# Moving the second head's exponentials on ScalarE from a gate slot of the second half to an output slot of the first

## The chip, the cores and the metric

One core of a Trainium2 chip runs the kernel. The metric is the device time of one execution in microseconds, median over the runs. The core has five engines with a queue of instructions each, executed in order: TensorE (PE in the profile; PEld its weight loads), ScalarE (ACT), VectorE (DVE), GpSimd (POOL) and SyncE (SP, which issues DMAs). They meet through semaphores.

## The reference, cut to what matters

Eight images of 512 channels by 32 x 32 tokens pass through a group norm, a selective-scan layer with two heads, a residual, a second group norm and a 1 x 1 convolution. The scan's recurrence, for each head, with `dt` from a softplus and eight states:

```python
dA = jnp.exp(dt[:, :, None, :] * A[None, :, :, None])
dB = dt[:, :, None, :] * Bt
def step(h, inp):
    dA_t, dB_t, x_t, C_t = inp
    h = dA_t[:, :, None, :] * h + dB_t[:, :, None, :] * x_t[..., None]
    y_t = jnp.einsum('bhds,bhs->bhd', h, C_t)
    return (h, y_t)
...
y = y * jax.nn.silu(gate) + res
return jax.nn.silu(jnp.einsum('oc,bchw->bohw', out_proj_w, y) + out_proj_b[None, :, None, None])
```

`gate` and `res` are themselves Silu outputs of an input projection. Tokens are sorted by a permutation of each head ahead of the scan and sorted back behind it.

## The kernel before, in words

The scan is done in chunks of 32 tokens. Within a chunk the recurrence becomes products with exp(cumulated dt times A), the tile `decay` (128 partitions x 8 states x 256); across chunks it is a small matrix of links. `decay` is one buffer that both heads use in turn.

Three images are in flight. `run` walks through steps i: image i (called a) is projected and scattered into scan order, image i - 1 (b) is scanned, image i - 2 (c) gets its gate, residual, output projection and last convolution. In the texts here "batch n" is the step in which image n is b. A step has four stages, the same on each engine: `front` (input projection and short convolution of a), `mix` (scan of b woven into gate and output of c), `tail` (statistics, dbc product of a, transposes) and `fin` (last convolution of c, splitting of the next image). Steps 3 to 6 are one hardware loop, the others are written out. Every engine has its own order of work, fixed at build time by these functions.

`mixer` (L462) builds `mix`. It goes over two halves n of the tokens (512 each) with eight slots each. Slots 0 to 3 are gate slots, one for each 128 channels: TensorE writes the gate product (L628 to L630, twelve f16 matmuls in a split product), transposes the scan output of c out of `yg` (L793), and computes the residual product. ScalarE reads out the gate (Silu, L1036), applies a second Silu in place (L1039) and reads out the residual (L1044). VectorE multiplies (L1496) and adds (L1499) to `u` (which shares the buffer `u_xs`). Slots 4 to 7 are output slots: TensorE multiplies the four `u` tiles by `out_w` (L804, f32, eight matmul records a slot), ScalarE reads out with Silu (L1055), VectorE adds to x (L1507) and takes statistics (L1509). The three products of a gate slot and those of the output slots pass through three PSUM banks (`c_ps`) in turn; a product waits until its bank was read out.

The scan of b is woven in by `STEP_AT`: in slots 1 to 4 of half n, ahead of the slot's own work, each engine calls `scan_step` for head n with steps 0 to 3, and in slot 6 (`LAST_SLOT`) of the first half step 4 (`LAST_STEP`), the scan output of head 0. The second head's output follows in `tail`. For images 0, 1 and 7 (`shifted`) the first half's slots are two later, since there part of the preparation runs in the slots.

Steps, by engine: in step 0 ScalarE computes the eight exponentials of `decay` for the head (L996) after a wait for VectorE's last use of the buffer (`s_mul`); VectorE waits for them and computes `w_end` (L1436) and `v_in` (L1440); GpSimd spreads both (L1658). In step 1 VectorE builds the links (L1450) and multiplies `decay` by C (L1423) and by dt (L1457). In step 2 TensorE sums states (L738, L746), VectorE sums over states (L1462, the last use of `decay`) and applies a mask (L1466, into `wide`), ScalarE copies out of PSUM (L1008, L1016). Step 3 applies the links (L756 to L758, L1021). Step 4 is the scan output: TensorE's L775 and L776, and VectorE's L1479. For head 0 alone, ScalarE's step 0 also has one Exp over `v_in` (L990) and two over the links (L1002).

Silu and Exp need different tables of ScalarE, and a table load (`ACT_TABLE_LOAD`) stands ahead of each change of function. Behind `mix`, GpSimd scatters the rows of a (L1687) once the group norm's factor is computed, SP loads them in scan order (L581), stores results and loads x (L587).

ScalarE's part of step 0, the wait and the exponentials:

```python
after(act, s_mul, hb * MUL)
for s in range(S):
    nc.scalar.activation(decay[:, s, :], dsum[:, h, :], ACT.Exp, scale=a_row[:, h, s:s + 1]).then_inc(s_dec, 1)
```

Of the kernel before, what the change touches and what calls it, by code (L numbers as in the profile page):

```python
# [116 lines left out]
def build(nc, t):  # L117
    with ExitStack() as ctx:
# [9 lines left out]
        def after(eng, semaphore, value):  # L128

            if not (isinstance(value, int) and value <= 0):  # L130
                eng.wait_ge(semaphore, value)
# [277 lines left out]
        def p_scan(b):  # L409

            return 1 + P_NORM + P_NORM * (b + 1) + P_USES * b
# [13 lines left out]
        STEP_AT = {1: 0, 2: 1, 3: 2, 4: 3}  # L425
        LAST_STEP, LAST_SLOT = 4, 6

        def run(eng, prologue, front, mix, tail, fin):

            def step(i, a0, a, b, c):
                at, bt, ct = (i if a else None), (i - 1 if b else None), (i - 2 if c else None)
                if isinstance(i, int) and i == 1:

                    front(1, None, None)
                    mix(2, 0, None)
                    tail(2, None, 0, None)
                    fin(2, 1, 0, None)
                    return
                front(at, bt, ct)  # L440
                mix(i + 1 if a0 else None, bt, ct)
                tail(i + 1 if a0 else None, at, bt, ct)
                fin(i + 1 if a0 else None, at, bt, ct)
            prologue()
            step(0, True, True, False, False)
            step(1, True, True, True, False)
            step(2, True, True, True, True)
            with eng.Fori(3, NB - 1) as i:
                step(i, True, True, True, True)
            step(NB - 1, False, True, True, True)  # L450
            step(NB, False, False, True, True)
            step(NB + 1, False, False, False, True)

        def alone(b):

            return isinstance(b, int) and b in (0, NB - 1)

        def shifted(b):

            return isinstance(b, int) and b in (0, 1, NB - 1)  # L460

        def mixer(scan_step, mixing, late, fill, stats=None):  # L462

            def mix(a0, b, c):
                for n in range(NN):
                    shift = 2 if shifted(b) and n == 0 else 0
                    for slot in range(2 * KT):
                        if b is not None:
                            if shift and slot in (1, 2):
                                late(b, slot - 1)  # L470
                            if slot - shift in STEP_AT:
                                scan_step(b, n, STEP_AT[slot - shift])
                            elif slot == (2 * KT - 1 if shift else LAST_SLOT) and (n == 0 or alone(b)):
                                scan_step(b, n, LAST_STEP)
                        if isinstance(b, int) and b == 0:
                            fill(n, slot)
                        if c is not None:
                            mixing(c, n, slot)
                        if stats and a0 is not None and n == NN - 1 and slot >= KT:
                            stats(a0, slot - KT)  # L480
            return mix

        def last_batch(b):
            return isinstance(b, int) and b == NB - 1
# [128 lines left out]
        def _(pe):  # L613
# [265 lines left out]
            def fin(a0, a, b, c):  # L879
                if c is not None:  # L880
                    for m in range(EARLY if last_batch(b) else KT):
                        for n in range(NN):
                            last_conv(c, m, n)

            run(pe, prologue, front, mixer(scan_step, mixing, late, fill), tail, fin)

        @block.scalar
        def _(act):
# [95 lines left out]
            def scan_step(b, h, step):  # L985
                hb = b * NH + h
                if step == 0:
                    if h == 0:
                        act.wait_ge(s_vsc, b + 1)
                        nc.scalar.activation(v_in[:, :, :, :], v_in[:, :, :, :], ACT.Exp).then_inc(s_vexp, 1)  # L990
                        act.wait_ge(p_out, p_scan(b) + P_D + 1)
                    if h == 0:
                        act.wait_ge(a_ready, (b + 1) * A_USES + (A_DBCT if not last_batch(b) else 0))
# [3 lines that stand above are left out]
                    if h == 0:  # L997
                        after(act, s_link, hb * 3)
                        act.wait_ge(p_ready, p_scan(b) + P_L + 1)
                        w = NH * NCH  # L1000
                        for hh in range(NH):
                            ins = nc.scalar.activation(link[:, hh, :, :], p_ps[:, 0:NJ * w].rearrange("p (j h c) -> p h j c", j=NJ, h=NH)[:, hh, :, :],  # L1002
                                                       ACT.Exp, scale=a_col[:, hh:hh + 1])
                        ins.then_inc(p_out, 1)
                elif step == 2:
                    after(act, b_ready, (hb - 1) * B_USES + B_H + 1)
                    act.wait_ge(b_ready, hb * B_USES + B_SUM + 1)
                    nc.scalar.activation(s_sb[:, :, :].rearrange("p j d -> p (j d)"), b_ps[B_SUM % B_BANKS][:, :],  # L1008
                                         ACT.Copy).then_inc(b_out[B_SUM % B_BANKS], 1)
                    after(act, b_ready, hb * B_USES)  # L1010
                    if isinstance(b, int) and hb == 0:
                        act.wait_ge(s_vzero, 1)
                    act.wait_ge(b_ready, hb * B_USES + B_VT + 1)
                    for gg in range(GJ):
                        own = slice(gg * Q, (gg + 1) * Q)
                        ins = nc.scalar.activation(vt[:, :, :].rearrange("p (j g) t -> p g j t", j=NJ)[own, gg, :, :],  # L1016
                                                   b_ps[B_VT % B_BANKS][own, 0:NJ * P].rearrange("p (j t) -> p j t", j=NJ), ACT.Copy)
                    ins.then_inc(b_out[B_VT % B_BANKS], 1)
                elif step == 3:
                    act.wait_ge(b_ready, hb * B_USES + B_H + 1)  # L1020
                    nc.scalar.activation(h_sb[:, :, :].rearrange("p j d -> p (j d)"), b_ps[B_H % B_BANKS][:, :],  # L1021
                                         ACT.Copy).then_inc(b_out[B_H % B_BANKS], 1)
# [103 lines left out]
            def fin(a0, a, b, c):  # L1126
                part = 0
                for m in range(KT):
                    for n in range(NN):
# [3 lines left out]
                        if c is not None and m < (EARLY if last_batch(b) else KT):  # L1133
# [3 lines left out]
                            if second_last(b) and n == 0:  # L1137
                                normalise(b, m)

            run(act, prologue, front, mixer(scan_step, mixing, late, fill), tail, fin)  # L1140

        @block.vector
        def _(dve):
# [423 lines left out]
            def prologue():  # L1568
# [18 lines left out]
                for kt in range(KT):  # L1587
                    split_xa(0, kt)

            run(dve, prologue, front, mixer(scan_step, mixing, late, fill, norm_stats), tail, fin)  # L1590

# [179 lines left out]
```

## Time and profile before

| what | value |
| --- | --- |
| median of 3 runs | 1446.54 us (1444.3 to 1447.42) |
| profiled execution, its own time | 1445.72 us |
| its span in the profile | 1443.9 us |
| TensorE busy | 1238.7 us, 86% |
| VectorE busy | 811.7 us, 56% |
| ScalarE busy | 714.6 us, 49% |
| GpSimd busy | 429.2 us, 30% |

The span runs from the first to the last instruction of the profile; the execution's own time has some work around it. Rows of the timeline give start and duration in microseconds, engine, line, operation, tile written and tiles read, the count of merged instructions, and in brackets the engine's idle time just before, with what ended it.
### The profile page before, as it was taken

What the parts mean: (1) busy time and instruction counts of PE and PEld (TensorE: products, weight loads), DVE (VectorE), ACT (ScalarE), POOL (GpSimd) and SP (SyncE); (2) the same over time, 40 slices, a digit from 0 to 9 for tenths busy, and PEclk for the clock granted to TensorE, in tenths of its full rate; (3) what the DMA queues carried; (4) which work ended last, traced back from release to release, by engine and by line L of the source; (5) the groups of instructions that cost most, each with busy time, mean ns of one, the idle gap of its engine ahead of it and who ended that gap; (6) DMA issues with size and microseconds to landing.
All of it is one profiled execution on the core that took longest, in us unless ns stands there. A gap on an engine that the chain in (4) does not pass through costs nothing.

```text
span 1443.9 us, 16076 instructions
## 1 busy us (share of the span) xinstructions
PE 1238.7 (86%) x5453; PEld 631.5 (44%) x5453; DVE 811.7 (56%) x1193; ACT 714.6 (49%) x977; POOL 429.2 (30%) x451
## 2 busy tenths in 40 slices
PE   1775648899999989998999998999999988897997
PEld 0342423455345454545345454545445444452443
DVE  5855665556565747655564756556573643564333
ACT  3353525444673476455573376355663465325334
POOL 0051625303612073203712083204711171105200
PEclk9976759999999999999999999999999998997998
DMA  6117333200833047200842047201831063301102
GB/s 245 71 44 228 98 123 110 59 30 24 272 97 84 1 144 245 58 29 27 277 106 64 0 164 223 70 17 65 292 71 48 8 232 101 77 30 59 30 1 87
DMA packets 83168, 144.81 MB, mean 100 GB/s; under 512 B 25504, under 2 KB 58288, under 8 KB 80944
## 3 DMA queue, kind: packets, MB, share of 16 engines
q1 hardware_dynamic: 69392, 109.46, 24.0%
q0 software_dynamic: 12288, 34.68, 7.4%
q8 instruction: 27, 0.44, 0.1%
q10 hardware_dynamic: 1440, 0.05, 0.1%
q14 instruction: 21, 0.17, 0.0%
HBM read 92.19 MB, written 51.98 MB: 100 GB/s over the span
## 4 chain that ended last, share of the span: by engine, by line
PE 38%; issue 18%; DVE 14%; ACT 12%; POOL 10%; DMA 6%; SPq 1%; ACTq 0%; DVEq 0%; POOLq 0%
PE c_ps L804 12%; POOL rows L1687 6%; PE c_ps L628 5%; PE c_ps L630 5%; PE c_ps L629 5%; DMA x<-in_x 4%; ACT decay L996 2%; DVE decay L1423 2%; DVE d_rhs L1462 2%; POOL yg L1628 2%; PE a_ps L628 2%; PE a_ps L629 2%; PE a_ps L630 2%; PE b_ps L775 2%; PE b_ps L776 1%
## 5 line engine op out<-in xcount | busy, mean ns | idle before, releaser
L804 PE MATMUL c_ps<-u_xs,out_w 128*128 128x512 f32 x512 | 228.7, 598 | 4.6 <-ACT gr L1036 3.7
L628 PE MATMUL c_ps<-xn,in_w 128*128 128x512 f16 x448 | 172.2, 384 | 22.7 <-ACT gr L1036 21.3
L629 PE MATMUL c_ps<-xn,in_w 128*128 128x512 f16 x448 | 171.5, 383 | 0.0
L630 PE MATMUL c_ps<-xn,in_w 128*128 128x512 f16 x448 | 171.5, 383 | 0.0
L1687 POOL DMA_INDIRECT rows<-rows_sb,idx_a x128 | 151.8, 1186 | 33.5 <-issue 28.8
L1055 ACT ACTIVATE gr<-c_ps,out_b 128x512 f32<-128x512 f32 x64 | 44.0, 687 | 237.8 <-PE c_ps L804 237.8
L1628 POOL DMA_INDIRECT yg<-y_rows,idx_c x128 | 148.1, 1157 | 37.8 <-issue 36.8
L804 PEld LDWEIGHTS c_ps<-u_xs,out_w 128*128 128x128 f32 x512 | 96.7, 191 | 120.5 <-issue 104.9
L628 PE MATMUL a_ps<-decay,in_w 128*128 128x512 f16 x256 | 103.3, 404 | 31.8 <-ACT u_xs L974 16.7
L1607 POOL TENSOR_TENSOR rs<-gv,cst 128x4 f32<-128x4 f32 (+1 forms) x11 | 15.0, 1361 | 371.7 <-DVE gv L1289 371.7
L1658 POOL TENSOR_TENSOR w_own<-w_end,cst 128x256 f32<-128x256 f32 x16 | 9.9, 621 | 375.6 <-DVE w_end L1436 375.6
L629 PE MATMUL a_ps<-wide,in_w 128*128 128x512 f16 x256 | 103.1, 403 | 0.0
L630 PE MATMUL a_ps<-decay,in_w 128*128 128x512 f16 x256 | 102.9, 402 | 0.0
L1496 DVE TENSOR_TENSOR u_xs<-c_ps,gr 128x512 f32<-128x512 f32 x64 | 44.1, 689 | 103.0 <-ACT gr L1039 91.2
L775 PE MATMUL b_ps<-xp,wide 128*128 128x256 f32 x256 | 83.9, 412 | 12.4 <-DVE wide L1466 12.4
L1507 DVE TENSOR_TENSOR x<-x,gr 128x512 f32<-128x512 f32 x56 | 38.7, 692 | 99.2 <-ACT gr L1055 99.2
L1044 ACT ACTIVATE gr<-c_ps,in_b,w_back 128x512 f32<-128x512 f32 x64 | 49.5, 774 | 83.6 <-PE c_ps L630 83.6
L628 PE MATMUL c_ps<-xn,last_w 128*128 128x512 f16 x224 | 85.9, 383 | 4.5 <-DVE xn L1540 4.5
L1036 ACT ACTIVATE gr<-c_ps,in_b,w_back 128x512 f32<-128x512 f32 x64 | 49.7, 776 | 76.8 <-PE c_ps L630 76.6
L629 PE MATMUL c_ps<-xn,last_w 128*128 128x512 f16 x224 | 85.7, 383 | 0.0
L630 PE MATMUL c_ps<-xn,last_w 128*128 128x512 f16 x224 | 85.7, 382 | 0.0
L776 PE MATMUL b_ps<-h_sb,vt 128*128 128x256 f32 x256 | 82.1, 404 | 0.0
(214 smaller groups left out, 2345.2 us busy)
## 6 DMA issues: line engine op xcount, KB each, us to landing
xp<-rows SPq DMA_DIRECT2D x16, 1092.0 KB, 7.4
xa<-in_x SPq DMA_DIRECT2D x8, 2048.0 KB, 9.7
y_rows<-xp SPq DMA_DIRECT2D x16, 1024.0 KB, 4.6
x<-in_x SPq DMA_DIRECT2D x28, 512.0 KB, 4.9
rows_sb<-c_rows SPq DMA_DIRECT2D x56, 256.0 KB, 4.6
out<-x SPq DMA_DIRECT2D x28, 512.0 KB, 3.0
xn<-in_in_w SPq DMA_DIRECT2D x1, 2048.0 KB, 7.8
rows<-rows_sb,idx_a POOLq DMA_INDIRECT x128, 3.1
```

The source lines that it names most:

```text
L628: nc.tensor.matmul(out, w[:, 0, kt, cols], hi[kt], start=kt == 0, stop=False)
L629: nc.tensor.matmul(out, w[:, 0, kt, cols], lo[kt], start=False, stop=False)
L630: mm = nc.tensor.matmul(out, w[:, 1, kt, cols], hi[kt], start=False, stop=kt == KT - 1)
L775: nc.tensor.matmul(yp, m_blk[:, g, :, :].rearrange("p c q -> p (c q)"), xp[:, h, g, 0:DH], start=True, stop=False)
L776: mm = nc.tensor.matmul(yp, vt[:, g, :], h_sb[:, g // GJ, :], start=False, stop=True)
L804: mm = nc.tensor.matmul(c_ps[c_bank(c, use)][:, :], out_w[:, kt, m * P:(m + 1) * P], u[:, kt, :], start=kt == 0, stop=kt == KT - 1)
L1036: nc.scalar.activation(gt[:, m % 2, :], c_ps[c_bank(c, use)][:, :], ACT.Silu, bias=in_b[:, 2 * KT + m:2 * KT + m + 1], scale=w_back[:, 1:2 ...
L1044: nc.scalar.activation(rt[:, m % 2, :], c_ps[c_bank(c, use)][:, :], ACT.Silu, bias=in_b[:, KT + m:KT + m + 1], scale=w_back[:, 1:2]).then_ ...
L1055: nc.scalar.activation(rt[:, m % 2, :], c_ps[c_bank(c, use)][:, :], ACT.Silu, bias=out_b[:, m:m + 1]).then_inc(c_out[c_bank(c, use)], 1)
L1496: V.tensor_tensor(u[:, m, :], c_ps[c_bank(c, use)][:, :], gt[:, m % 2, :], ALU.mult).then_inc(c_out[c_bank(c, use)], 1)
L1628: nc.gpsimd.indirect_dma_start(out=yg[:, gg, h * DH:(h + 1) * DH], out_offset=None, in_=t["y_rows"][:, :], in_offset=bass.IndirectOffsetOn ...
L1687: nc.gpsimd.indirect_dma_start(out=t["rows"][:, :], out_offset=bass.IndirectOffsetOnAxis(ap=idx_a[:, h * G + g:h * G + g + 1], axis=0), in ...
```

## The change

`mixer` gets a flag `exps_early`, and ScalarE alone sets it. In steps whose b is not shifted (images 2 to 6), ScalarE calls `scan_step(b, 1, 0)`, the second head's exponentials, in slot 6 of the first half ahead of that slot's read-out, and leaves out the same call in slot 1 of the second half. The orders of the other engines, the waits, the buffers and all instructions stay as they are.

```diff
-        def mixer(scan_step, mixing, late, fill, stats=None):
+        def mixer(scan_step, mixing, late, fill, stats=None, exps_early=False):
...
                             if shift and slot in (1, 2):
                                 late(b, slot - 1)
-                            if slot - shift in STEP_AT:
+                            early = exps_early and not shifted(b)
+                            if early and n == 0 and slot == LAST_SLOT:
+                                scan_step(b, 1, 0)
+                            if slot - shift in STEP_AT and not (early and n == 1 and STEP_AT[slot] == 0):
                                 scan_step(b, n, STEP_AT[slot - shift])
...
-            run(act, prologue, front, mixer(scan_step, mixing, late, fill), tail, fin)
+            run(act, prologue, front, mixer(scan_step, mixing, late, fill, exps_early=True), tail, fin)
```

## Rows read from the trace of the kernel before

**Rows 1.** Page, parts 1 and 4: busy time by engine, the chain that ended last

```profile
PE 1238.7 (86%) x5453; PEld 631.5 (44%) x5453; DVE 811.7 (56%) x1193; ACT 714.6 (49%) x977; POOL 429.2 (30%) x451
PE 38%; issue 18%; DVE 14%; ACT 12%; POOL 10%; DMA 6%; SPq 1%; ACTq 0%; DVEq 0%; POOLq 0%
```

**Rows 2.** Groups by line, ScalarE: shapes, count, busy us, mean ns, idle before

```profile
L990 ACT ACTIVATE v_in<-v_in 128x128 f32<-128x128 f32 x8 | 2.5, 310 | 2.1 <-DVE v_in L1409 2.0
```

**Rows 3.** Timeline, ScalarE, batch 3, second half: start us, us, engine line, idle before

```profile
625.89 1.28 ACT L996 ACT_TABLE_LOAD   x1
627.19 3.30 ACT L996 ACTIVATE decay<-dsum,a_row 128x256 f32<-128x256 f32 x8
630.50 1.28 ACT L1036 ACT_TABLE_LOAD   x1
631.80 0.78 ACT L1036 ACTIVATE gr<-c_ps,in_b,w_back 128x512 f32<-128x512 f32 x1
```

**Rows 4.** Timeline, TensorE, batch 3, second half

```profile
621.87 0.60 PE L793 MATMUL c_ps<-cst,yg 128*128 128x128 f32 x4
...
627.49 0.60 PE L793 MATMUL c_ps<-cst,yg 128*128 128x128 f32 x4
...
632.63 0.39 PE L628 MATMUL c_ps<-xn,in_w 128*128 128x512 f16 x1 [1.96 <-ACT gr L1036]
...
636.92 0.60 PE L793 MATMUL c_ps<-cst,yg 128*128 128x128 f32 x4
...
648.23 13.90 PE L804 MATMUL c_ps<-u_xs,out_w 128*128 128x512 f32 x32
```

**Rows 5.** Windows, batch 3: busy us of PE, PEld, DVE, ACT, POOL; PEclk; DMA

```profile
633.00:637.00 4.00, 4.00 (x13) 1.50 (x11) 3.54 (x6) 0.91 (x2) 0.00 (x0) 0.57 0.00 0
```

**Rows 6.** Timeline, VectorE, batch 3: end of the first head, then the second

```profile
594.62 3.69 DVE L1462 TENSOR_REDUCE d_rhs<-decay 128x256 f32<-128x2048 f32 x1
...
625.98 0.69 DVE L1499 TENSOR_TENSOR u_xs<-u_xs,gr 128x512 f32<-128x512 f32 x1 [1.75 <-ACT gr L1044]
630.52 0.26 DVE L1436 TENSOR_TENSOR w_end<-decay,dtb 128x64 f32<-128x64 f32 x1 [3.84 <-ACT decay L996]
...
634.15 0.69 DVE L1499 TENSOR_TENSOR u_xs<-u_xs,gr 128x512 f32<-128x512 f32 x1 [0.19 <-DVE u_xs L1496]
...
648.66 0.69 DVE L1499 TENSOR_TENSOR u_xs<-u_xs,gr 128x512 f32<-128x512 f32 x1 [0.19 <-DVE u_xs L1496]
```

**Rows 7.** Timeline, ScalarE, batch 3, first half: the second and third output read-out

```profile
605.71 0.69 ACT L1055 ACTIVATE gr<-c_ps,out_b 128x512 f32<-128x512 f32 x1 [2.75 <-PE c_ps L804]
616.05 0.69 ACT L1055 ACTIVATE gr<-c_ps,out_b 128x512 f32<-128x512 f32 x1 [9.65 <-PE c_ps L804]
```

**Rows 8.** Timeline, TensorE, batch 2, second half, then batch 6, second half

```profile
473.66 0.39 PE L628 MATMUL c_ps<-xn,in_w 128*128 128x512 f16 x1 [1.96 <-ACT gr L1036]
476.26 0.60 PE L793 MATMUL c_ps<-cst,yg 128*128 128x128 f32 x4
...
487.66 14.30 PE L804 MATMUL c_ps<-u_xs,out_w 128*128 128x512 f32 x32
1115.43 0.39 PE L628 MATMUL c_ps<-xn,in_w 128*128 128x512 f16 x1 [2.02 <-ACT gr L1036]
...
1129.38 14.09 PE L804 MATMUL c_ps<-u_xs,out_w 128*128 128x512 f32 x32
```

**Rows 9.** Chain of waits, after batch 3's second half: start us, us, what

```profile
671.84 1.08 POOL rows L1687
...
698.09 4.71 DMA rows<-rows_sb,idx_a
...
705.37 10.75 DMA x<-in_x
```

**Rows 10.** Windows of 4 us at half clock: the first and the last in batches 2 to 6

```profile
396.00:400.00 4.00, 4.00 (x11) 1.37 (x9) 3.93 (x5) 3.94 (x6) 3.51 (x4) 0.50 0.79 258
...
1040.00:1044.00 4.00, 4.00 (x14) 1.57 (x13) 3.90 (x5) 3.94 (x5) 3.80 (x3) 0.65 0.97 356
```

## The prediction

> **What bounds the kernel now.** I read the page first: TensorE is busy for 86% of the span and heads the chain that ended last with 38%, ScalarE for 49% [rows 1]. So a shorter ScalarE is worth nothing in itself; only what ScalarE makes TensorE (or the chain behind it) wait for counts. The 16 exponentials of a batch stand in two blocks of eight, one for each head. The second head's block is what this change moves, so I looked at the second half of one whole batch on three engines, in the timeline. I take batch 3, and say below where the others differ.
>
> The reader should see this in ScalarE's rows: after the read-out of gate slot 0 comes a load of the Exp table (1.28 us), eight exponentials (3.30), a load of the Silu table (1.28), and only then the read-out of slot 1's gate, at 631.80 [rows 3]. The block is 5.86 us of pure delay. TensorE has three banks for this product, and a slot uses all three (gate, transposes, residual), so the gate of slot 2 needs the bank that slot 1's gate sits in. It waits for that read-out, by the trace 1.96 us idle [rows 4]. In full: from one slot's transposes to the next slot's are 621.87 to 627.49, 5.62 us; a gate product takes 2.60 (473.66 to 476.26 in batch 2 [rows 8]), so from transposes to the next gate are 5.62 - 2.60 = 3.02. Here they are 627.49 to 632.63, 5.14 [rows 4]. The stall is 2.12 us. Batch 6's idle row reads 2.02 in place of 1.96 [rows 8], so 2.18 there.
>
> VectorE is held by the same block: its w_end of the second head waits 3.84 us for the exponentials, and the end of slot 1 (second L1499) comes at 634.15 [rows 6]. From there a long run of VectorE work (links, times C, times dt, sum, mask) leads without a gap to the last u of the half at 648.66, and the output projection's last K step needs that u. So behind the removed wait a second one stands ready: in batch 2 the 32 matmuls of the output projection take 14.30 us, in batch 3 13.90 [rows 4, 8]. The 0.40 more is the wait for that u.
>
> What lies behind the half in the chain of waits? GpSimd's scatters from 671.84 on, their landing at 698.09, loads of x from 705.37 [rows 9], then the next batch. Each is released by the one ahead of it, the first of them by the statistics over the finished x. There is one chain around the batch, and the second half lies on it.
>
> **What changes.** Only ScalarE's order, and only for batches 2 to 6: 0, 1 and 7 count as shifted and keep theirs. No engine gets more or less work: eight exponentials and two table loads move from gate slot 1 of the second half to output slot 6 of the first, ahead of that slot's read-out. The block issues no DMA, and no queue of SP or GpSimd is touched. On ScalarE's own queue it passes four things that used to go first: the read-outs of slots 6 and 7, and the gate and residual read-outs of slot 0.
>
> *Where it goes.* Between the second and the third output read-out ScalarE idles 9.65 us (605.71 + 0.69 to 616.05) [rows 7], since TensorE computes the first head's scan output there. The block runs from 606.40 to 606.40 + 5.86 = 612.26. Ahead of it stands one new wait, for VectorE's sum over the first head's decay (they share the buffer): that ends at 594.62 + 3.69 = 598.31 [rows 6], 8 us early. Queued behind that wait is slot 6's read-out, and for that wait VectorE's addition to x and, by way of the bank, the transposes of slot 0. Cost in the first half: 0. The cover is those 9.65 us; without it the block would cost up to its 5.86 us a batch.
>
> *The Silu load* may go off at once, or only when slot 6's product is ready; no row shows this order, so I bound it. At 0 it is hidden. At 1.28 the read-out ends at 616.05 + 1.28 + 0.69 = 618.02, and its bank is wanted at 621.87 [rows 4], so the sum loses nothing either way. Nearer is 0: ScalarE idled 2.0 us for VectorE ahead of the v_in exponential and not ahead of its load [rows 2], so a load has gone out ahead of such a wait.
>
> *What goes from TensorE's path.* The stall: 2.12 us in batches 2 to 5, 2.18 in batch 6. In batch 3 also a stretch at half clock: after the stall the granted clock is 0.57 from 633 to 637, which is mostly the 1.2 GHz level [rows 5], and the gate product takes 632.63 to 636.92, 4.29 us [rows 4], against 2.60: another 1.69. And the wait at the output projection's last u, if VectorE gains enough: 0.40 in batch 2 (14.30 - 13.90), 0.19 in batch 6 (14.09 - 13.90) [rows 4, 8]; batches 4 and 5 have the same idle row of 1.96 as batch 2, and I take them as equal to it.
>
> *Does VectorE gain enough?* Its slot 0 ended at 625.98 in this half; with ScalarE free, slot 1 follows one slot later, at 625.98 + 5.62 = 631.60 in place of 634.15, so 2.55 earlier [rows 6]. With the same work in between, the last u is there at 648.66 + 0.69 - 2.55 = 646.80. TensorE's output projection moves from 648.23 to 648.23 - 3.81 = 644.42, and its fourth K step comes after six matmuls of 13.90 / 32 = 0.434, at 647.03. VectorE is ahead by 0.2 us. That is the next thing to be late, with next to nothing to spare; I count the wait as gone.
>
> *Sum.* Batch 3: 2.12 + 1.69 = 3.81. Batches 2, 4 and 5: 2.12 + 0.40 = 2.52 each, 7.56. Batch 6: 2.18 + 0.19 = 2.37. Together 13.7 us off the profiled span of 1443.9, so 1430.2. That execution took 1445.72, 1.8 more than its span, and the median of the runs is 0.8 above that: 1430.2 + 1.8 + 0.8 = **1432.8 us**.
>
> *The clock, row and rule.* The five stalls are alike, and only batch 3's is followed by half clock, which I count at 1.69. The Trainium skill ("TensorE: Matmul & The Clock Gate", Part 1, "What's actually happening") says that the gate follows how busy the engine has been lately, and that its watching runs free of the kernel. By that rule the 1.69 belongs to no stall in particular and may turn up elsewhere when everything moves; the sum would be 12.0 and the time 1434.5.
>
> **Rivals.**
>
> *Half clock lands on other work.* From batch 2 to 6 I count nine such stretches, from 396 to 1044 [rows 10], mostly after a wait in the tail or in the front, in other places from batch to batch. A shift of 2.5 us a batch deals them anew. If each of the five batches got one more on its bound stretch: 5 x 1.69 = 8.4 back, 1441.2. For it: they don't repeat in the same place. Against: a wait ahead of matmuls is removed and none is added. The skill's free-running watch, above, speaks for it.
>
> *The chain behind gives it back.* If the scatters or the loads of x [rows 9] started when something other than the finished x lets them, the 13.7 us would become a longer wait there: 1446.5, no change. For it: they take over 30 us of the batch. Against: the rows follow one another from release to release, and nothing in the transfers is due before.
>
> *Slower: the block holds the read-out of slot 6.* Its place is the wait for VectorE's sum. Block and read-out together are 5.86 + 0.69 = 6.55 us and have to be done at 621.87, so nothing is lost while the block starts by 615.3. Each us later stalls the transposes of slot 0 by one, in five batches; from 615.3 + 13.7 / 5 = 618.0 on, the loss exceeds the gain. Starting at 619.5, say, it would lose 1.5 net per batch: 1454. Against: the sum ends at 598.3 [rows 6] and ScalarE is free at 606.4 [rows 7], over 11 us from that point.
>
> **How the numbers follow.** The forecast gets 0.84, half clock elsewhere 0.08, the chain 0.05, slower 0.03. About 0.2%, 2.9 us, is what a measurement here can tell from no change (the three runs span 3.1 us). The first two cases are faster by more: 0.92; the third is the same: 0.05; the last slower: 0.03. For the range, three of the half-clock stretches fewer or more: 3 x 1.69 = 5.1 around 1432.8, so 1427.7 to 1437.9, which also takes in 12.0 for the sum, both ends of the Silu load, and a last u that is late by up to 1 us in each batch. Rounded, **1427.5 to 1438**.
>
> **What would show it.** Right: in batches 2 to 6 the block of loads and exponentials stands in the gap ahead of the third output read-out; TensorE's row at slot 2's gate of the second half has no idle; w_end waits for nothing; the output projection's 32 matmuls take near 13.9 us; the distance between batches falls by 2.4 to 2.6 us, once by 3.8. Wrong: ScalarE's read-out of slot 6 comes later than TensorE's product by more than the 0.2 us of now and transposes wait; a wait of TensorE on VectorE appears in slots 2 to 4; the half-clock stretches are more; or TensorE's half is shorter and the wait ahead of the scatters or for x longer by as much.

## The result and the profile after

| | before | after |
| --- | --- | --- |
| median of the runs | 1446.04 us (4 runs, 1444.3 to 1447.42) | 1428.13 us (4 runs, 1425.22 to 1430.77) |
| ratio | | 0.9879, 95% interval 0.9861 to 0.9897 |
| profiled execution, its span | 1443.9 us | 1428.9 us |

The change is faster, by 17.9 us in the medians and by 15.0 us between the two profiled spans; 1432.8 was forecast, with 1427.5 to 1438. All lines of the code stand three lower in the kernel after (L996 is now L999, and so on).

ScalarE's timeline after, batch 3, from the second output read-out of the first half to the second half's slot 1:

```profile
602.91 0.69 ACT L1058 ACTIVATE gr<-c_ps,out_b 128x512 f32<-128x512 f32 x1 [2.75 <-PE c_ps L807]
603.62 1.28 ACT L999 ACT_TABLE_LOAD   x1
604.91 3.30 ACT L999 ACTIVATE decay<-dsum,a_row 128x256 f32<-128x256 f32 x8
608.23 1.28 ACT L1058 ACT_TABLE_LOAD   x1
613.25 0.69 ACT L1058 ACTIVATE gr<-c_ps,out_b 128x512 f32<-128x512 f32 x1 [3.74 <-PE c_ps L807]
...
624.89 0.78 ACT L1039 ACTIVATE gr<-c_ps,in_b,w_back 128x512 f32<-128x512 f32 x1 [1.81 <-PE c_ps L633]
```

The block stands in the old 9.65 us gap [rows 7] and ends at 609.51. ScalarE still waits 3.74 us for the product behind it. Slot 1's gate is read out as soon as TensorE has it; nothing stands in between, where there had been 5.86 us [rows 3].

TensorE's timeline after, batch 3, second half (transposes of slots 0, 1, 2 and 3, output projection, dbc product):

```profile
619.08 0.60 PE L796 MATMUL c_ps<-cst,yg 128*128 128x128 f32 x4
...
624.69 0.60 PE L796 MATMUL c_ps<-cst,yg 128*128 128x128 f32 x4
...
630.31 0.60 PE L796 MATMUL c_ps<-cst,yg 128*128 128x128 f32 x4
...
637.30 0.60 PE L796 MATMUL c_ps<-cst,yg 128*128 128x128 f32 x4
...
641.62 13.92 PE L807 MATMUL c_ps<-u_xs,out_w 128*128 128x512 f32 x32
655.47 3.63 PE L819 MATMUL a_ps<-xf,dbc_w 128*34 128x512 f32 x16
```

Slots 0, 1 and 2 now follow one another by 5.61 and 5.62 us. Before, slot 2's transposes came 9.43 us behind slot 1's (627.49 to 636.92 [rows 4]). The output projection takes 13.92.

VectorE's timeline after, batch 3: end of slot 0, the second head's w_end, end of slot 1, last u of the half:

```profile
623.18 0.69 DVE L1502 TENSOR_TENSOR u_xs<-u_xs,gr 128x512 f32<-128x512 f32 x1 [1.74 <-ACT gr L1047]
623.79 0.26 DVE L1439 TENSOR_TENSOR w_end<-decay,dtb 128x64 f32<-128x64 f32 x1
...
628.80 0.69 DVE L1502 TENSOR_TENSOR u_xs<-u_xs,gr 128x512 f32<-128x512 f32 x1 [1.75 <-ACT gr L1047]
...
643.37 0.69 DVE L1502 TENSOR_TENSOR u_xs<-u_xs,gr 128x512 f32<-128x512 f32 x1 [0.19 <-DVE u_xs L1499]
```

w_end waits for nothing (before, 3.84 us [rows 6]), and slot 1 ends 5.62 us behind slot 0, as was worked out.

To compare whole batches I take two marks of TensorE's timeline: the first head's state sums (L738, after L741), and the dbc product behind the second half (L816, after L819). In microseconds:

| batch | marks before | marks after | less | to the next batch's sums: before | after |
| --- | --- | --- | --- | --- | --- |
| 2 | 70.88 | 68.25 | 2.63 | 88.10 | 88.81 |
| 3 | 72.07 | 68.27 | 3.80 | 90.55 | 89.63 |
| 4 | 70.85 | 68.25 | 2.60 | 89.28 | 88.96 |
| 5 | 70.88 | 68.25 | 2.63 | 89.33 | 90.92 |
| 6 | 70.45 | 68.03 | 2.42 | | |

Between the marks 14.08 us went, in the five batches that changed. All else gave 15.0 - 14.1 = 0.9, and that is what three larger parts leave: the four distances between the batches cost 1.1 in all, the stretch ahead of batch 2's sums gave 0.9 (431.02 to 430.14), and all that lies behind batch 6's dbc product gave 1.1 (300.50 to 299.42). The change touches neither of the last two.

### The profile page after: what moved, and what is told of

It is laid out like the page before. It is cut to its first block, busy times and chain, and to the rows that moved or that the text cites. A ratio compares the mean times of both kernels' runs of the same rounds, so it can differ in the third digit from the quotient of the medians.

```text
span 1428.9 us, 16076 instructions
## 1 busy us (share of the span) xinstructions
PE 1236.8 (87%) x5453; PEld 632.4 (44%) x5453; DVE 807.6 (57%) x1193; ACT 714.6 (50%) x977; POOL 430.5 (30%) x451
## 4 chain that ended last, share of the span: by engine, by line
PE 42%; issue 17%; POOL 13%; DVE 11%; ACT 9%; DMA 7%; SPq 1%; ACTq 0%; DVEq 0%; POOLq 0%
PE c_ps L807 12%; POOL rows L1690 7%; PE c_ps L631 6%; PE c_ps L633 6%; PE c_ps L632 6%; DMA x<-in_x 4%; POOL yg L1631 3%; POOL gate_p L1688 2%; PE b_ps L778 2%; PE b_ps L779 2%; PE a_ps L631 1%; DMA rows<-rows_sb,idx_a 1%; ACT decay L999 1%; PE a_ps L632 1%; PE a_ps L633 1%
## 5 line engine op out<-in xcount | busy, mean ns | idle before, releaser
L1039 ACT ACTIVATE gr<-c_ps,in_b,w_back 128x512 f32<-128x512 f32 x64 | 49.6, 776 | 85.3 <-PE c_ps L633 85.1
L1126 ACT ACTIVATE gr<-c_ps,last_b,w_back 128x512 f32<-128x512 f32 x64 | 49.7, 776 | 62.3 <-PE c_ps L633 62.3
```

The source lines that it names most:

```text
L1039: nc.scalar.activation(gt[:, m % 2, :], c_ps[c_bank(c, use)][:, :], ACT.Silu, bias=in_b[:, 2 * KT + m:2 * KT + m + 1], scale=w_back[:, 1:2 ...
L1126: nc.scalar.activation(quarter[mn % 4], c_ps[c_bank(c, use)][:, :], ACT.Identity, bias=last_b[:, m:m + 1], scale=w_back[:, 2:3]).then_inc( ...
```

## The experiments

Every kernel is the changed one with the edit shown. The marks are read from its profile.

**The same kernel again**, in two further sets of runs.

> The changed kernel unaltered, to see how far its time goes from run to run. Theory (the ordering is fixed, what differs between runs is where the half-clock stretches fall): within batches 2 to 6 the distance from the first head's state sums (L741) to the dbc product (L819) is 68.0 to 68.3 us again in each, in any run; runs differ by 2 to 6 us, and the granted clock over the span is higher in the faster ones. Rival (something in the moved block differs from run to run): that distance differs from the first profile by 0.5 us or more in some batch without a half-clock stretch in it.

Measured: 1429.25 against 1444.13, ratio 0.9897 (0.9877 to 0.9916). The marks are 68.01 to 68.29 us apart in the five batches. The six runs go from 1426.1 to 1432.29.

> The changed kernel unaltered on the chip of these runs, to compare with them: 1424 to 1431.

Measured: 1430.79 against 1444.06, ratio 0.9888 (0.9868 to 0.9908), runs from 1426.1 to 1431.32; marks 68.04 to 68.28. So in three profiled executions nothing in the changed stretch differs; the differences lie between the batches and at the two ends. Granted clock and time go together only loosely: in the second of these sets the four runs near 1431 had 0.933 or 0.934, the two near 1426 had 0.941 and 0.937; in the first the fastest had 0.937 and a run at 1429.61 had 0.938. The expectation that faster runs have the higher clock held for the ends and not run by run.

**The block left out.**

```diff
-                    for s in range(S):
+                    if skip_exps:
+                        nc.scalar.activation(decay[:, 0, 0:1], dsum[:, h, 0:1], ACT.Copy).then_inc(s_dec, S)
+                    for s in range(0 if skip_exps else S):
```

> In batches 2 to 6 the second head's eight exponentials and their two table loads are left out; one copy of a single column per partition stands in their place in output slot 6 of the first half and raises the semaphore by eight. Theory (in its new place the block is wholly hidden): the same time as the changed kernel, within 2 us, and 68.0 to 68.3 us from the first head's state sums to the dbc product. Rival (the new place still costs something, and the gain is only the difference of two costs): faster than the changed kernel by over 3 us.

Measured: 1430.89, ratio 0.9909 (0.9889 to 0.9929), beside 0.9897 of the changed kernel in the same set. Marks 68.03 to 68.28. ScalarE's timeline, batch 3:

```profile
605.16 0.19 ACT L999 ACTIVATE decay<-dsum 128x1 f32<-128x1 f32 x1
614.92 0.69 ACT L1060 ACTIVATE gr<-c_ps,out_b 128x512 f32<-128x512 f32 x1 [9.56 <-PE c_ps L807]
```

The gap is open again at 9.56 us, and no time comes of it. In its new place the block costs nothing.

**One output slot later.**

```diff
-                            if early and n == 0 and slot == LAST_SLOT:
+                            if early and n == 0 and slot == LAST_SLOT + 1:
```

> The block one output slot later, ahead of slot 7's read-out. Theory (the place matters: slot 6 has the 9.65 us gap of the scan output, slot 7 only 2.75): the block ends 5.86 us after slot 6's read-out, so slot 7's comes 3.1 us late and the residual product of gate slot 0 waits for its bank, 1.0 to 1.2 us a batch; the gain falls by 5 to 6 us in all, to about 1434 where the changed kernel takes 1428. Rival (all that matters is that the block has left gate slot 1): the same as the changed kernel within 2 us.

Measured: 1437.07, ratio 0.9951 (0.9931 to 0.997), 7.8 us above the changed kernel in the medians. The marks are 69.18 to 69.38 apart, 1.1 more in each batch. ScalarE's timeline, batch 3:

```profile
612.22 0.69 ACT L1058 ACTIVATE gr<-c_ps,out_b 128x512 f32<-128x512 f32 x1 [9.65 <-PE c_ps L807]
612.93 1.28 ACT L999 ACT_TABLE_LOAD   x1
614.22 3.30 ACT L999 ACTIVATE decay<-dsum,a_row 128x256 f32<-128x256 f32 x8
617.53 1.28 ACT L1058 ACT_TABLE_LOAD   x1
618.83 0.69 ACT L1058 ACTIVATE gr<-c_ps,out_b 128x512 f32<-128x512 f32 x1
```

and TensorE's, same kernel, the residual product of slot 0:

```profile
619.57 0.39 PE L631 MATMUL c_ps<-xn,in_w 128*128 128x512 f16 x1 [0.93 <-ACT gr L1058]
```

Five batches of 1.1 are the 5 to 6 us that were expected; the medians differ by 2 more, which is within what one kernel does from run to run. Read the idle time of the read-outs: 9.65 us go by unused, then the block runs where there is no room, and the bank of slot 7 comes free too late.

**One output slot earlier.**

```diff
-                            if early and n == 0 and slot == LAST_SLOT:
+                            if early and n == 0 and slot == LAST_SLOT - 1:
```

> The block one output slot earlier, ahead of slot 5's read-out. Theory: that read-out comes 3.1 us late, VectorE does its addition before the first skip (L1482), so the third scan output product (L778) waits some 2.7 us for its bank in each of five batches, and the whole gain is about given back: within 3 us of the kernel before, 1439 to 1447. Rival (ScalarE has idle time enough in any output slot): the same as the changed kernel within 3 us.

Measured: 1444.43 in the median of 12 runs (1442.46 to 1456.4), ratio 1.0015 (0.9995 to 1.0036): the whole gain gone. Marks 70.97 to 71.14, 2.9 more than with the change. Timeline, batch 3: VectorE's addition to x, then TensorE's third scan output:

```profile
609.22 0.69 DVE L1510 TENSOR_TENSOR x<-x,gr 128x512 f32<-128x512 f32 x1 [5.03 <-ACT gr L1058]
...
611.35 0.70 PE L778 MATMUL b_ps<-xp,wide 128*128 128x256 f32 x2 [2.61 <-DVE xp L1482]
```

ScalarE delays VectorE's addition to x, VectorE is then late for the skip, and TensorE waits 2.61 us for that. One slot decides between all of the gain and none.

**Half of the block moved**: four exponentials in slot 6, four left in gate slot 1.

```diff
-                                scan_step(b, 1, 0)
+                                scan_step(b, 1, 0, 0)
...
+                            if early and n == 1 and slot in STEP_AT and STEP_AT[slot] == 0:
+                                scan_step(b, 1, 0, 1)
...
-                    for s in range(S):
+                    for s in range(S) if part is None else range(part * S // 2, (part + 1) * S // 2):
```

> Four of the second head's exponentials stand in output slot 6 of the first half, four stay in gate slot 1 of the second, each group with its two table loads. Theory (3.74 us of a block in gate slot 1 are covered by TensorE's work on the banks, and the rest is a stall): the block left there is 5.86 - 1.65 = 4.21 us, the stall falls from 2.12 to about 0.5, VectorE moves 1.65 earlier, so 1.6 to 1.8 us a batch are won: 8 to 10 us below the kernel before. Rival (the two table loads are what hurts): no more than 2 us below the kernel before.

Measured: 1435.46 against 1444.06, ratio 0.9934 (0.9913 to 0.9955), 8.6 us. Marks 69.23 to 69.29 in batches 2 to 5: 1.6 less than before in the three without the half clock. TensorE's timeline, batch 3, gate of slot 2 and output projection:

```profile
630.80 0.39 PE L633 MATMUL c_ps<-xn,in_w 128*128 128x512 f16 x1 [0.36 <-ACT gr L1041]
...
644.77 14.28 PE L809 MATMUL c_ps<-u_xs,out_w 128*128 128x512 f32 x32
```

The stall falls with the length of the block: that is 1.65 us shorter in this slot, and the idle time falls by 1.60, from 1.96 to 0.36. Two table loads are still in the slot; they count by their length and not beyond it.

**VectorE made later**, by three or six small products ahead of the second head's links.

```diff
+                    if h == 1 and not shifted(b):
+                        for a in range(3):
+                            V.tensor_tensor(extra[:, a, :], chain[:, 0, :, :, :].rearrange("p g s c -> p (g s c)"),
+                                            chain[:, 1, :, :, :].rearrange("p g s c -> p (g s c)"), ALU.mult)
```

> In slot 2 of the second half VectorE does three more small products (into a buffer of their own) ahead of the second head's links, in batches 2 to 6; three such take 0.6 us in the row of the links. Theory (after the change VectorE is the next to be late, by the forecast's count 0.2 us ahead): the distance from the first head's state sums to the dbc product grows from 68.25 by 0.3 to 0.5 us in batches 2 to 5, with the wait at the output projection of the second half or at the transposes of slot 3; 1 to 3 us over the changed kernel. Rival (VectorE has more to spare): 68.25 unchanged.

Measured: 1434.07 against 1445.31, ratio 0.9914 (0.9895 to 0.9932). Marks 68.86 to 68.89 in batches 2 to 5: 0.62 more, above the 0.3 to 0.5 of the theory. (The changed kernel itself was not run in this set, so the marks are what can be compared.) Timeline, batch 3: VectorE's last u, then TensorE's output projection:

```profile
645.41 0.69 DVE L1507 TENSOR_TENSOR u_xs<-u_xs,gr 128x512 f32<-128x512 f32 x1 [0.19 <-DVE u_xs L1504]
...
643.31 14.28 PE L808 MATMUL c_ps<-u_xs,out_w 128*128 128x512 f32 x32
```

> Six such products, 1.2 us. Theory: the distance grows by 0.9 to 1.1 us in batches 2 to 5, so that the second three cost their full 0.6; 4 to 6 us over the changed kernel. Rival: 68.25 unchanged, or less than 0.3 more.

Measured: 1436.55, ratio 0.9926 (0.9903 to 0.9948). Marks 69.45 to 69.49: 1.22 more, a little above the theory. TensorE's timeline, batch 3, transposes of slot 3 and output projection:

```profile
639.91 0.66 PE L797 MATMUL c_ps<-cst,yg 128*128 128x128 f32 x4 [0.64 <-DVE u_xs L1504]
...
644.29 14.27 PE L808 MATMUL c_ps<-u_xs,out_w 128*128 128x512 f32 x32
```

Each 0.6 us costs 0.6, the first as much as the second, but that does not mean that VectorE has no margin. The records of the single matmuls tell the rest. In the changed kernel the last u of batch 3 ends at 644.06 and the matmul that needs it, the seventh, starts at 644.19; in batches 2 to 5 it is 0.14 to 0.16 us behind the u. With three extra products the u ends at 646.10 and the seventh starts 0.05 behind it, at 646.16: that is the hand-over, and the margin is the difference, about 0.1 us. Counted from the first head's sums, the seventh matmul then starts 0.50 to 0.54 us later than in the changed kernel. The other 0.1 is lost behind it: the eighth follows after 0.53 us where it takes 0.43 without a wait. Before the change this 0.53 stands there too, in each batch with that wait.

**The other three images as well.**

```diff
-                            early = exps_early and not shifted(b)
-                            if early and n == 0 and slot == LAST_SLOT:
+                            early = exps_early
+                            if early and n == 0 and slot == (2 * KT - 1 if shift else LAST_SLOT):
```

> The block moves in images 0, 1 and 7 as well (there to slot 7 of the first half, where the scan output stands in those). Theory: batches 1 and 7 have the same stall at gate slot 2 of the second half and lose it, 2.4 to 2.6 us each, batch 0 has no gate slots and changes by less than 1 us: 4 to 6 us below the changed kernel, and beyond both. Rival (these batches are bound by something else): within 1.5 us of the changed kernel.

Measured: 1423.15 against 1430.79 of the changed kernel and 1444.06 of the one before in the same set; ratio to before 0.9842 (0.9817 to 0.9867). It beats both, the changed kernel by 7.6 us, where 4 to 6 were expected. Batch 1's marks fall from 61.61 to 59.21, 2.4 us as expected. In batch 7, from the first head's sums to the norm's first matmul (L646, here L649), it is 71.37 in the changed kernel (second set) and 68.95 here: 2.42. Batch 0 did better than expected: from the first to the second head's sums it is 26.31 in the changed kernel (second set) and 21.97 here, 4.3 us where less than 1 was expected. TensorE's timeline, batch 0, the second head's state sums, in the changed kernel (second set) and here:

```profile
171.87 1.94 PE L741 MATMUL b_ps<-xp,w_own 128*32 128x256 f32 x16 [5.06 <-POOL w_own L1661]
...
166.38 1.07 PE L741 MATMUL b_ps<-xp,w_own 128*32 128x256 f32 x16 [0.98 <-POOL w_own L1661]
```

That batch has no gate slots of another image, and so no stall there. But its exponentials stood behind a read-out for which ScalarE idled 14.15 us; now they run inside that idle time, VectorE's w_end no longer waits 3.98 us for them, and TensorE's wait for GpSimd's spread of it falls from 5.06 to 0.98. That the block was late for VectorE was counted in the other batches and overlooked in this one. ScalarE's timeline, batch 1:

```profile
282.89 0.69 ACT L1058 ACTIVATE gr<-c_ps,out_b 128x512 f32<-128x512 f32 x1 [2.90 <-PE c_ps L807]
283.59 1.28 ACT L999 ACT_TABLE_LOAD   x1
284.89 3.30 ACT L999 ACTIVATE decay<-dsum,a_row 128x256 f32<-128x256 f32 x8
293.68 1.28 ACT L1058 ACT_TABLE_LOAD   x1 [5.49 <-PE c_ps L807]
294.98 0.69 ACT L1058 ACTIVATE gr<-c_ps,out_b 128x512 f32<-128x512 f32 x1
```

## Why the prediction was right, and where not

- **The bound.** It was said that the second half of a batch lies on one chain, with the block in gate slot 1 ahead of everything. Shown: with half the exponentials gone from there TensorE's idle time is less by about their length, with the whole block gone there is none.
- **The new place costs nothing.** Shown by leaving the block out there. Slots 5 and 7 show that this was the slot's own gap and not idle time in general: 2.9 and 1.1 us a batch, with the waits that were named. On its way the block also passes slot 0's second Silu (L1039 before the change), which the count of four left out; it made no difference.
- **The Silu load** was bounded by 0 and 1.28. Both occur: in batch 3 it goes off at once (608.23, then the wait), in batch 6 only behind the wait:

```profile
1087.36 1.28 ACT L1058 ACT_TABLE_LOAD   x1 [5.03 <-PE c_ps L807]
```

Both are hidden, as the marks of batch 6 show: 68.03 here, and 68.03 with the block left out.

- **The sum.** 13.7 against 14.08 between the marks. The stall and the half clock of batch 3 came out as 3.80 for 3.81. The other batches gave 2.60 to 2.63 for 2.52, and batch 6 2.42 for 2.37. The missing tenth is a term that I had not read: the wait for VectorE was taken from the output projection alone, 0.40, while from the second head's sums to the dbc product batch 2 took 22.51 and now takes 22.02, 0.49 in all; the 0.09 stood at the transposes of slot 3, which took 0.66 us in place of 0.60 and began 0.03 late. From one batch's sums to the next one's the distance fell by 1.0 to 4.7 us and not by 2.4 to 3.8 as was forecast, for what lies between the marks' ends and the next sums moved as well.
- **VectorE is ahead by 0.2 us.** The order was right: VectorE is the next to be late, and the wait was gone with nothing added. The size was not: the margin is about 0.1, since the u is 0.14 to 0.16 us ahead of its matmul and the hand-over takes 0.05. And a wait there costs 0.1 more than its own length, a term that the count did not have.
- **The half clock.** This step missed. I took batch 3's 1.69 us as won. Between the marks it is. But from batch 2 to 6 there are nine such stretches after the change as there were before [rows 10], and the last of them is now twice as long; behind batch 2, where before there was one at 516, there are now two. The Trainium skill ("TensorE: Matmul & The Clock Gate", Part 1, "What's actually happening") says that the gate's watch over the engine does not restart with the kernel. The trace agrees that the 1.69 belonged to no stall in particular. Batch 7 keeps its block and its stall. TensorE's timeline, batch 7, gate and transposes of slot 2 in the second half, first before the change, then after:

```profile
1261.07 0.49 PE L628 MATMUL c_ps<-xf,in_w 128*128 128x512 f16 x1 [2.02 <-ACT gr L1036]
...
1265.35 0.60 PE L793 MATMUL c_ps<-cst,yg 128*128 128x128 f32 x4
...
1246.65 0.39 PE L631 MATMUL c_ps<-xf,in_w 128*128 128x512 f16 x1 [2.01 <-ACT gr L1039]
...
1249.26 0.60 PE L796 MATMUL c_ps<-cst,yg 128*128 128x128 f32 x4
```

The stall is the same, and the gate product behind it takes 4.28 us in one profile and 2.61 in the other. The windows there, before and after, with the granted clock third from the end:

```profile
1261.00:1265.00 4.00, 3.94 (x11) 1.51 (x12) 3.14 (x6) 1.31 (x3) 0.00 (x0) 0.57 0.01 4
...
1246.00:1250.00 4.00, 3.35 (x18) 1.85 (x19) 2.55 (x6) 2.38 (x4) 0.07 (x1) 1.00 0.02 4
```

Windows after, behind batches 4 and 5:

```profile
820.00:824.00 4.00, 4.00 (x17) 3.44 (x16) 0.89 (x5) 2.55 (x4) 2.93 (x4) 0.58 0.00 0
...
868.00:872.00 4.00, 4.00 (x12) 1.45 (x11) 3.93 (x5) 3.95 (x5) 2.29 (x2) 0.61 0.66 198
976.00:980.00 4.00, 3.44 (x17) 3.13 (x18) 1.41 (x9) 1.30 (x3) 2.06 (x3) 0.62 0.00 0
...
1024.00:1028.00 4.00, 2.31 (x6) 0.89 (x7) 2.72 (x4) 3.98 (x5) 1.62 (x2) 0.59 0.74 242
1028.00:1032.00 4.00, 4.00 (x12) 1.41 (x10) 3.52 (x6) 3.19 (x5) 4.00 (x4) 0.55 0.90 330
```

Behind batch 4 (88.96 us to the next sums) two windows are mostly at half clock, behind batch 5 (90.92) three: 1.96 us apart with the same work. That the half clock is the cause was not tested by itself. Over all eleven profiles, the ten distances behind batches 2 to 5 with two stretches, one of them twice as long, are 90.5 to 91.5 us, and the 29 with two single ones 88.8 to 90.6: that speaks for it, though behind batches 3 and 4 of the kernel before, with two single stretches each, it took 90.55 and 89.28.

- **The total.** 17.9 us in the first set of runs, 14.9 and 13.3 in the two later ones, where 13.7 was forecast. That it came out so near is in part luck. From batch 2's sums to batch 6's dbc product, the distances between the batches included, the three profiles of the changed kernel are 13.0, 12.7 and 12.3 us shorter than the one before: between the 13.7 and the 12.0 that the prediction gave for a half clock that turns up elsewhere. The stretches ahead and behind, which the change leaves alone, gave 2.0, 3.9 and 2.3 more; batch 7's half clock is one part of it. With one profile of the kernel before, more can't be said of them, and what went beyond in the first set is within what the same kernel does from run to run (1425.2 to 1432.3).
- **The rivals.** Half clock on other work: as many stretches as before, not five more. The chain behind giving it back: the distance to the next sums rose in two batches and fell in two, by 1.1 us more in all. The block holding the read-out: not in slot 6; in slot 7 it does just that.

## What to carry to other kernels

An in-order engine with idle time is not free everywhere: look for the gap whose owner waits for nothing else, and compare its length with the whole block, table loads included. Here one slot to either side lost 1.1 or 2.9 us a batch of a gain of 2.6. When a stall goes, work out which engine arrives next; if it comes out within a few tenths, treat it as a tie, and look there for the next change.

## What was not expected of the hardware

A table load of ScalarE goes out ahead of the wait of its instruction in the loop's batches, 2 to 5 (in batch 3 at 608.23, with 3.74 us of idle time behind it) and behind it in batch 6 and in batch 1 of the last experiment (1087.36 and 293.68, after 5.03 and 5.49 us of idle time). There it adds 1.28 us to the read-out; a gap that seems to fit to a tenth may not.
